# Graph attention over four graphs a core: loads on one queue, the first graph turned by halves, and every engine's order changed

## What was changed

All loads but that of `vectors` go out on SyncE's queue, in a new order. The first graph is transposed and emptied by halves of its nodes (`turn_half`, `hT_half_out`), and the projection of a half waits for that half alone. The transposes of graph 0 stand before the first fold. Prelu, mask and exponential of the first inner layer, and the statistics, means and centring, are calls per tile now, so that tiles of different heads can be interleaved. The three self-loop masks that VectorE did for graphs 0 to 2 are GpSimd's. The fillers are 10 and 4 products, where they were 10, 3 and 2. VectorE takes other PSUM banks' contents than before (`TURNS_BY_VECTOR` and the calls), and the lists of all engines and all bank numbers are new. The diff is cut to its core:

```diff
@@ -20,9 +20,10 @@
 EPS = 1e-5
 BANKS = 8
 BANK_COLUMNS = 512
-
-
-TURNS_BY_VECTOR = {(0, 0), (0, 2), (1, 1), (1, 2), (1, 3), (3, 1)}
+HALVES = (0,)
+
+
+TURNS_BY_VECTOR = {(0, 1), (0, 2), (1, 0), (1, 2), (1, 3), (2, 2), (2, 3), (3, 3)}
 
...
+        def h_turned(n, g, t=T - 1):
+
+            return g + 1 + (0 if n else sum(i < g or (i == g and t == T - 1) for i in HALVES))
 
...
                 else:
                     eng.wait_ge(xl1b_ps, count(g - 2))
-            eng.wait_ge(hT_ps[n], count(g))
+            eng.wait_ge(hT_ps[n], h_turned(n, g))
             relu(eng, hT[n][g % 2][:].rearrange("p c n -> p (c n)"), bank[b][:]).then_inc(hT_ready[n][g], 1)
+
+        def hT_half_out(eng, g, t, b):
+            if g >= 2:
+                eng.wait_ge(wh_ps, count(g - 2, T))
+            eng.wait_ge(hT_ps[0], h_turned(0, g, t))
+            relu(eng, hT[0][g % 2][:, :, t * P:(t + 1) * P], bank[b][:, 0:NN].rearrange("p (c n) -> p c n", c=KC)).then_inc(hT_ready[0][g], 1)
...
@@ -296,18 +291,20 @@
         def _(sp):
             load_x0(sp, 0)
             load_x0(sp, 1)
+            load_wT(sp, 0)
+            load_w(sp, 0)
             load_x(sp, 1)
+            load_adj(sp, 0)
+            load_x(sp, 2)
             load_x(sp, 3)
-            load_adj(sp, 0)
+            load_adj(sp, 1)
             load_wT(sp, 1)
+            load_w(sp, 1)
             load_adj(sp, 2)
-            load_adj(sp, 1)
+            load_adj(sp, 3)
             load_b2(sp)
-            load_x(sp, 2)
-            load_adj(sp, 3)
+            load_wT(sp, 2)
             load_w(sp, 2)
-            load_w(sp, 1)
-            load_wT(sp, 2)
 
 
...
@@ -353,18 +350,21 @@
             more_constants()
             rstd_of(0, 0)
             rstd_of(0, 1)
+            rstd_of(0, 2)
+            far_of(pool, 1)
             far_of(pool, 2)
-            far_of(pool, 1)
-            rstd_of(0, 2)
+            self_loops(pool, 0)
             rstd_of(0, 3)
             rstd_of(1, 0)
+            rstd_of(1, 1)
+            rstd_of(1, 2)
+            self_loops(pool, 1)
+            rstd_of(1, 3)
             add_b2(pool, 0)
+            add_b2(pool, 1)
+            add_b2(pool, 2)
+            self_loops(pool, 2)
             self_loops(pool, 3)
-            rstd_of(1, 1)
-            add_b2(pool, 1)
-            rstd_of(1, 2)
-            add_b2(pool, 2)
-            rstd_of(1, 3)
             add_b2(pool, 3)
 
         @block.scalar
...
-            def prelu_1(g, hd):
+            def prelu_1(g, hd, t):
                 before = ago(g, hd, Y1_SLOTS)
                 if before:
                     act.wait_ge(p1T_ps, count(before[0], H, before[1] + 1))
                 act.wait_ge(src1_in[g], 16)
                 act.wait_ge(cols1_ready, count(g, T))
-                for t in range(T):
-                    act.activation(y1[slot(g, hd, Y1_SLOTS)][:, t, :], src1[g % 2][:, hd, :], ACT.Prelu,
-                                   bias=cols1[g][:, 1, hd, t:t + 1], alpha=SLOPE).then_inc(y1_ready, 1)
-
-            def exp_1(g, hd):
+                act.activation(y1[slot(g, hd, Y1_SLOTS)][:, t, :], src1[g % 2][:, hd, :], ACT.Prelu,
+                               bias=cols1[g][:, 1, hd, t:t + 1], alpha=SLOPE).then_inc(y1_ready, 1)
+
+            def exp_1(g, hd, t):
                 y = y1[slot(g, hd, Y1_SLOTS)]
-                for t in range(T):
-                    act.wait_ge(s1_ready, count(g * H + hd, T, t + 1))
-                    act.activation(y[:, t, :], y[:, t, :], ACT.Exp, bias=shift1[g][:, hd, t:t + 1], scale=-1.0,
-                                   accum_out=den1[g][:, hd, t:t + 1]).then_inc(p1_ready, 1)
+                act.wait_ge(s1_ready, count(g * H + hd, T, t + 1))
+                act.activation(y[:, t, :], y[:, t, :], ACT.Exp, bias=shift1[g][:, hd, t:t + 1], scale=-1.0,
+                               accum_out=den1[g][:, hd, t:t + 1]).then_inc(p1_ready, 1)
...
             load_vec(act)
-            load_wT(act, 0)
-            load_w(act, 0)
-            hT_out(act, 0, 0, 1)
-            prelu_0(0, 0, 5)
-            prelu_0(0, 1, 5)
...
+            hT_half_out(act, 0, 0, 0)
+            hT_half_out(act, 0, 1, 1)
+            hT_out(act, 0, 1, 5)
+            prelu_0(0, 0, 6)
+            prelu_0(0, 1, 6)
             exp_0(0, 0)
             exp_0(0, 1)
-            wh_out(act, 0, 0, 2)
-            wh_out(act, 0, 1, 3)
-            hp_out(0, 1)
-            prelu_0(1, 0, 4)
-            prelu_0(1, 1, 4)
-            hT_out(act, 0, 2, 5)
-            hT_out(act, 0, 3, 2)
+            wh_out(act, 0, 0, 3)
+            wh_out(act, 0, 1, 4)
+            prelu_0(1, 0, 5)
+            prelu_0(1, 1, 5)
+            hT_out(act, 0, 2, 1)
             exp_0(1, 0)
             exp_0(1, 1)
...
-                    else:
-                        dve.wait_ge(*((x_first, 16) if (g, t) == (0, 0) else (x_in[g], 16)))
-                    dve.bn_stats(stats[n][g][:, t, :], x_sb[g][:, t, :]).then_inc(stats_ready[n], 1)
-
-            def mean_of(n, g):
-                hold(dve, stats_ready[n], count(g, T), held_dve)
-                for t in range(T):
-                    dve.bn_aggr(mv[n][g][:, t, :], stats[n][g][:, t, :]).then_inc(mv_ready[n], 1)
+            def stats_of(n, g, t):
+                if n == 1:
+                    dve.wait_ge(x1_ready[g], 1)
+                else:
+                    dve.wait_ge(*((x_first, 16) if (g, t) == (0, 0) else (x_in[g], 16)))
+                dve.bn_stats(stats[n][g][:, t, :], x_sb[g][:, t, :]).then_inc(stats_ready[n], 1)
+
+            def mean_of(n, g, t):
+                hold(dve, stats_ready[n], count(g, T, t + 1), held_dve)
+                dve.bn_aggr(mv[n][g][:, t, :], stats[n][g][:, t, :]).then_inc(mv_ready[n], 1)
+
+            def centre(n, g, t):
+                if g >= 2:
+                    dve.wait_ge(hT_ps[n], h_turned(n, g - 2))
+                hold(dve, mv_ready[n], count(g, T, t + 1), held_dve)
+                dve.tensor_scalar(h[n][g % 2][:, t, :], x_sb[g][:, t, :], mv[n][g][:, t, 0:1], None,
+                                  ALU.subtract).then_inc(centred[g], 1)
 
...
-            stats_of(0, 0)
-            mean_of(0, 0)
-            centre(dve, 0, 0)
-            wa_out(0, 0)
-            stats_of(0, 1)
-            mean_of(0, 1)
-            centre(dve, 0, 1)
+            stats_of(0, 0, 0)
+            stats_of(0, 0, 1)
+            mean_of(0, 0, 0)
+            mean_of(0, 0, 1)
+            centre(0, 0, 0)
+            centre(0, 0, 1)
+            wa_out(0, 2)
+            stats_of(0, 1, 0)
+            stats_of(0, 1, 1)
+            mean_of(0, 1, 0)
+            mean_of(0, 1, 1)
+            centre(0, 1, 0)
+            centre(0, 1, 1)
+            stats_of(0, 2, 0)
+            cols_0(0, 3, 4)
...
+            clamp(3, 3)
+            elu(3, 3, 6)
             masked_2(2, 0)
+            lower_2(dve, 2, 0)
             masked_2(2, 1)
-            clamp(3, 2)
-            recip_2(1, 0, 4)
-            result(1, 0, 4)
-            elu(3, 2, 7)
-            lower_2(dve, 2, 0)
...
+            def turn_half(g, t, b, *before):
+                if (g, t) == (0, 0):
+                    pe.wait_ge(const_ready, 1)
+                free(before)
+                pe.wait_ge(centred[g], t + 1)
+                for c in range(KC):
+                    last = turn(bank[b][:, c * P:(c + 1) * P], h[0][g % 2][:, t, c * P:(c + 1) * P])
+                last.then_inc(hT_ps[0], 1)
+
             def spread(dst, col):
                 for t in range(T):
                     last = turn(dst[:, t * P:(t + 1) * P], col(t).to_broadcast([P, P]))
                 return last
 
             def project(dst, n, g, t, columns):
-                pe.wait_ge(hT_ready[n][g], 1)
+                pe.wait_ge(hT_ready[n][g], t + 1 if n == 0 and g in HALVES else 1)
                 for c in range(KC):
                     last = pe.matmul(dst, hT[n][g % 2][:, c, t * P:(t + 1) * P], w[n][:, c, columns], start=(c == 0), stop=(c == KC - 1))
...
             keep_busy(7, 10)
-            fold(0, 0, 0)
-            fold(0, 1, 0)
-            turn_h(0, 0, 1)
-            keep_busy(0, 3, (wa_ready, 1))
-            wh_tile(0, 0, 2)
-            wh_tile(0, 1, 3)
...
+            turn_half(0, 0, 0)
+            turn_half(0, 1, 1)
+            fold(0, 0, 2)
+            fold(0, 1, 2)
+            keep_busy(7, 4)
+            wh_tile(0, 0, 3)
+            wh_tile(0, 1, 4)
+            turn_h(0, 1, 5)
+            spread_0(0, 6)
             wh_tile(1, 0, 7)
-            wh_tile(1, 1, 0, (wa_ready, 1))
-            fold(1, 1, 6)
-            hp(0, 1, (hT_ready[0][0], 1))
-            spread_0(1, 4, (hT_ready[0][1], 1))
-            turn_h(0, 2, 5, (y0_ready, 2))
-            turn_h(0, 3, 2, (cols0_ready, 2), (wh_ready[0], 1))
-            keep_busy(1, 2, (pos_ready, 1))
...
+            spread_2(2, 3, (xl2_ready[2], 1))
+            xl2_head(3, 0, 1, 0, (xl2_ready[2], 2), (p1T_by_dve, 8))
+            xl2_head(3, 1, 1, 0)
```

(336 more changed lines are left out.)

425 lines of the change are left out of this document (113 added, 312 removed).

## The program it belongs to

```python
h = relu(layernorm(x))                       # layer 0
Wh = h @ W
e = leaky(Wh @ a1 [:, None] + Wh @ a2 [None, :]); e = where(adj > 0, e, -9e15)
x = x + leaky(softmax(e, axis=1) @ Wh)
h = relu(layernorm(x))                       # layer 1, mask = adj or diagonal
h = elu(gat(h, mask, W1, att_src1, att_dst1, b1))      # 4 heads of 128, concatenated
x = x + gat(h, mask, W2, att_src2, att_dst2, b2)       # 1 head of 256
```

## Baseline

| | before |
|---|---|
| time, median of 3 | 102.79 us (102.53 to 103.56) |
| span of the profiled execution | 100.5 us (slowest of 8 cores; the fastest 98.7) |
| TensorE busy | 93.6 us |
| VectorE busy | 75.2 us |
| ScalarE busy | 68.1 us |
| GpSimd busy | 19.6 us |
| granted TensorE clock | 1.000 on the slowest core |

### One profiled run, no edit

One profiled execution on the slowest core, in us unless ns is written; L12 is line 12 of the kernel. 1 busy time (PEld: TensorE's weight loads), 2 busy tenths in 40 slices (PEclk: granted clock), 3 DMA queues, 4 the chain that ended last, 5 costly groups with the idle time before them and its releaser, 6 DMA issues.

```text
span 100.5 us, 1852 instructions; the slowest of 8 cores (98.7 to 100.5 us)
## 1 busy us (share of the span) xinstructions
PE 93.6 (93%) x474; PEld 75.9 (76%) x475; DVE 75.2 (75%) x303; ACT 68.1 (68%) x198; POOL 19.6 (20%) x34
## 2 busy tenths in 40 slices
PE   6959999979999999989999999999999999998970
PEld 2247779858878996858888889888778888886550
DVE  0146246898686898889899999999989878970751
ACT  0402017293677999999599999998999968525410
POOL 4014494428200750520800000000000000000000
PEclk9999999999999999999999999999999999999999
DMA  2999999920004100070006000060000100111033
GB/s 55 156 245 343 308 282 192 257 101 0 7 2 152 57 3 0 2 202 13 3 2 197 11 0 0 2 194 24 3 0 0 52 0 0 52 59 52 0 104 104
DMA packets 4889, 8.13 MB, mean 81 GB/s; under 512 B 624, under 2 KB 2832, under 8 KB 4880
## 3 DMA queue, kind: packets, MB, share of 16 engines
q1 hardware_dynamic: 4320, 7.49, 25.9%
q10 hardware_dynamic: 560, 0.53, 2.2%
HBM read 6.96 MB, written 1.06 MB: 80 GB/s over the span
## 4 chain that ended last, share of the span: by engine, by line
PE 72%; DVE 8%; ACT 7%; DMA 5%; issue 4%; ACTq 0%; DVEq 0%
PE bank L903 16%; PE bank L973 14%; PE bank L962 13%; PE bank L861 12%; PE bank L996 7%; PE bank L925 5%; DMA w0T_raw<-w0T 5%; ACT y L398 2%; DVE y L630 2%; PE bank L882 2%; PE bank L880 2%; PE bank L867 1%; ACT pos L388 1%; ACT y L405 1%; ACT hT L149 1%
## 5 line engine op out<-in xcount | busy, mean ns | idle before, releaser
L903 PE MATMUL bank<-w_sb,hT 128*128 128x258 f32 (+2 forms) x96 | 24.6, 404 | 0.5 <-ACT hT L149 0.5
L903 PEld LDWEIGHTS bank<-w_sb,hT 128*128 128x128 f32 x96 | 18.7, 202 | 4.0 <-issue 0.9
L405 ACT ACTIVATE y<-y,shift 128x256 f32<-128x256 f32 x32 | 15.9, 508 | 0.0
L973 PE MATMUL bank<-w_sb,h2T 128*128 128x258 f32 x64 | 15.9, 383 | 0.0
L962 PE MATMUL bank<-p1T,xl 128*128 128x256 f32 x64 | 15.8, 382 | 0.0
L398 ACT ACTIVATE y<-src,cols 128x256 f32<-128x256 f32 x32 | 14.1, 508 | 0.0
L973 PEld LDWEIGHTS bank<-w_sb,h2T 128*128 128x128 f32 x64 | 11.8, 190 | 1.7 <-issue 0.2
L962 PEld LDWEIGHTS bank<-p1T,xl 128*128 128x128 f32 x64 | 11.5, 190 | 1.9 <-issue 0.6
L619 DVE CUSTOM_DVE_ANT_0 y<-y,far 128x256 f32<-128x256 f32 x32 | 12.7, 443 | 0.0
L861 PE MATMUL bank<-ident,y 128*128 128x128 f32 x80 | 11.9, 277 | 0.6 <-DVE y L630 0.6
L861 PEld LDWEIGHTS bank<-ident,y 128*128 128x128 f32 x80 | 9.4, 141 | 3.4 <-DVE y L630 1.7
(11 more groups left out here) (63 smaller groups left out, 138.4 us busy)
## 6 DMA issues: line engine op xcount, KB each, us to landing
src<-columns SPq DMA_DIRECT2D x4, 512.0 KB, 3.8
adj_sb<-adj SPq DMA_DIRECT2D x4, 256.0 KB, 8.8
w_sb<-w SPq DMA_DIRECT2D x2, 512.0 KB, 12.3
out<-x_sb SPq DMA_DIRECT2D x8, 128.0 KB, 1.7
x_sb<-x SPq DMA_DIRECT2D x3, 256.0 KB, 6.6
w1T_raw<-w1T SPq DMA_DIRECT2D x1, 512.0 KB, 8.4
w2T_raw<-w2T SPq DMA_DIRECT2D x1, 512.0 KB, 13.1
x_sb<-x SPq DMA_DIRECT2D x2, 128.0 KB, 3.6
```

What stands on the lines that cost most here:

```text
L405: act.activation(y[:, t, :], y[:, t, :], ACT.Exp, bias=shift1[g][:, hd, t:t + 1], scale=-1.0, accum_out=den1[g][:, hd, t:t + 1]).then_inc( ...
L903: last = pe.matmul(dst, hT[n][g % 2][:, c, t * P:(t + 1) * P], w[n][:, c, columns], start=(c == 0), stop=(c == KC - 1))
L973: last = pe.matmul(bank[b][:, 0:2 + D], h2T[g % 2][:, hd, t * P:(t + 1) * P], w[2][:, hd, :], start=(hd == 0), stop=(hd == H - 1))
```

## Timing with the edit

New time over old: 1.0106, so slower.

The changed kernel takes 103.96 us (median of 21 runs, 103.09 to 107.31), the kernel before 103.56 us beside it (median of 21 runs). The ratio is 1.0106, with a 95% interval of 1.0068 to 1.0144: the change makes the kernel about 1% slower.

The account below looks back on a forecast made before the run. TensorE was taken to bound the kernel, busy 93.6 us of a 100.5 us span. Gains of 0.3 (start), 0.9 (fillers) and 0.3 us (holes, net) sum to 1.5 us, giving 101.3 us, range 99.6 to 102.8.

Parts of the forecast that it names:

- the start: First 10 us: earlier loads start the first projection at about 10.2 us, not 10.29; 0.1 to 0.4 us gained, 0.3 taken.
- two fillers: TensorE at 21 us: the two filler products there go, gaining 0.9 us.
- the holes: TensorE's holes, 0.6 us in 20 to 30 us and 0.6 in 30 to 50: may close or move; 0.3 us net gain.
- TensorE was to go on at about 5.6 us: At the start: TensorE resumes then, a little over 1 us after x[0]'s second half lands at about 4.5 us.
- four fillers: Before the first projection: four filler products that wait for nothing take 1.8 us, at 0.44 us each.
- the fold: On TensorE before the first projection, after four transposes: it takes 1.87 us.
- the end of the kernel: Last projection to store keeps its form; VectorE's graph 2 second-layer masks may cost some tenths, taken in the net.
- lack of slack: VectorE and ScalarE are nearly full from 50 to 70 us, so a new order has little slack there.
- The strongest way to slower: Between 25 and 60 us TensorE waits for late tiles, 0.3 us some ten times: 3 us lost, about 104.6 us.

## Afterwards

### Why the prediction was wrong

The forecast was 101.3 us against 102.79, so 1.4% faster; measured was a ratio of 1.0106 (1.0068 to 1.0144), 1% slower, at 103.96 us, above the range of 99.6 to 102.8. The sum was 0.3 us for the start, 0.9 for two fillers and 0.3 for the holes.

**The main cause.** The change put three of GpSimd's additions of b2 in a row. Beside them VectorE's steps from SBUF to SBUF stretch (these sizes on six of the eight cores): two scales from 0.60 to 2.18 us and a mask from 0.42 to 1.48 us, 2.6 us in 4.0. TensorE then waits for VectorE: it idles 1.4 to 2.9 us between 45 and 55 us on every core, where it never idled before. With the additions left out and all else of the change kept, that hole is gone on all cores and the kernel takes 0.9745 (0.9562 to 0.9929) of the time before. With all four additions kept but spread out again it takes 0.9956 (0.9894 to 1.0018), and the mean span of a core is 99.0 us, against 100.0 with the row and 100.2 in the kernel before. With the additions moved to about 65 us the hole is gone from its place, and one of 0.5 to 1.1 us stands beside them. The kernel before, with its additions put in a row, gets holes of 0.9 us in all where it had none. So the row turns a gain of 1.2 us of mean span into one of 0.2.

**The start: right in sign, much too small.** The prediction gave it 0.3 us, from a first projection that starts at 10.2 us in place of 10.29. Over the eight cores the mean start went from 9.14 to 8.13 us and the mean length from 3.19 to 2.13 us, so the first projection ends 2.1 us earlier (12.33 less 10.26, rounded). Three terms of the working were mis-sized. TensorE was to go on at about 5.6 us and did so at 5.0 in the mean; four fillers were put at 1.8 us and took 1.03; the fold was put at 1.87 us, from core 0 of the kernel before, and took 1.05, as on core 1 before. And the clock was left out: in the kernel before five of the eight cores idled 1.1 to 1.4 us between 5 and 10 us, their granted clock read 0.50, the lower level of 1.2 GHz, from 9 to 10 us, and the first projection took 2.8 to 3.6 us. Idling alone does not settle it: core 4 idled 2.3 us there, kept its clock of 1.00 and took 2.01 us. In the changed kernel six of eight cores idle 0.0 to 0.8 us there, and seven of eight take 1.9 to 2.0 us. On four cores 0.5 to 1.2 us of it is given back at once: TensorE waits at 11 us for columns that stand behind the statistics of a late x[2] in VectorE's list.

**The fillers: right in sign, too large.** The two products that are gone were put at 0.9 us, 0.44 us each, which is the mean of the ten at the start of core 0 (4.42 us). Where they stood they took 0.60 us together, core 1 of the kernel before:

```profile
19.34 0.60 PE L867 MATMUL bank<-const-bfloat16-1.0 128*128 128x512 bf16 x2
```

From 20 to 30 us six of eight cores are without a hole.

**The holes: the step that failed.** The prediction took the new orders and the end of the kernel together as a gain of 0.3 us net from closed holes. The holes grew instead: TensorE idles 1.4 to 2.9 us more from 45 to 60 us on every core. The prediction weighed the lists of TensorE, ScalarE and VectorE and said nothing of GpSimd's, where the row of additions stands. Yet the trace of the kernel before held the warning, at a single addition, core 3 (count, then shortest, median and longest in ns):

```profile
L619 DVE CUSTOM_DVE_ANT_0 y<-y,far x32: 411/418/989, 34.5 to 78.1; 128x256 f32<-128x256 f32 x32
```

A full VectorE was seen (19.66 of 20 us from 50 to 70 us) and rightly called a lack of slack. The strongest way to slower was put at the right place, 25 to 60 us, with tiles that come too late, but as ten small waits from the order of ScalarE and VectorE, where it was mainly one stretch of VectorE. That its 104.6 us lies near the measured time is luck.

**What the loss does to the metric.** The mean span of a core over several runs is 100.0 us after and about 100.2 before: what the start gains, the middle gives back. The metric goes by the slowest core, but its span did not rise either: in the mean of the runs it is 101.7 us after (15 runs) and 101.7 before (10 runs, taken beside the experiments). What differs there is the rest of the time, outside the span of the slowest core: 2.1 to 2.2 us in all 21 runs of the changed kernel, 1.7 to 1.8 us in the 20 runs of the kernel before taken beside the experiments. No view shows what fills it, and it may not belong to the kernel: beside its first profile the kernel before took at least 102.53 us, with a slowest span of 100.5. So the row explains where the gain in span went, and why 0.2 us less of mean span comes out as about 1% more time, and not as the same time, stays open.

The clock is no sure part of it. In the profiled execution the granted clock falls in the middle on the two cores with the longest idle time (2.87 and 2.92 us), and the kernel without the additions has no such fall between 12 and 90 us in its profile. But with the old loads under the new orders one core idled 2.82 us at a time near 57 us and kept a clock of 1.00, while two others, behind holes of 2.2 us, fell to 0.55 and 0.62 in the mean of 2 us. Nor are low clocks more frequent after the change: 59 of 120 core spans have a mean clock under 0.99, where 48 of 80 had one before. Cores with a mean clock of about 0.98 have spans of 100.8 us in the mean after and 99.9 before, those under 0.975 have 101.5 and 101.3, those at 1.00 have 99.1 and 99.8.

The Trainium skill, "SBUF — State Buffer", section "SBUF: two separate sides", says of the port pair that VectorE and GpSimd share that it is "an exclusive lock, not a bandwidth split", taken by VectorE's steps in a 2-port mode or with two SBUF inputs. The traces agree as far as they show it: masks (two inputs in SBUF) stretch by up to 1.1 us and a pair of scales (SBUF to SBUF) by 1.6 us, the length of an addition being 1.27, while a step that reads PSUM beside the row kept its 0.47 us. That the scales run in a 2-port mode no run here shows. The section also says that the step which starts first keeps the pair and the other waits, whichever engine it is on; GpSimd's fourth addition, 2.73 us on six cores, fits that, though what held it was not isolated.

### What to carry to other kernels

An engine that is idle 80% of the time can still cost time, through what it shares with a full one: in a new plan, lay GpSimd's long SBUF steps beside VectorE's timeline, look for stretched durations (maximum against median) in the old trace, and keep such steps apart and out of the places where VectorE is full. When loads or fillers at the start change, take durations from several cores, as one core may have run at the lower clock. And a list that takes work of a later graph first ties the kernel to the order of its loads: under the old loads the new lists cost 7.5%.

### What the hardware showed that I had not expected

- Beside three additions in a row, 1.3 us each, three steps of VectorE (two scales and a mask) took 3.66 us in place of 1.02: one step seems to get through between two additions, and the next one waits again. The last single addition of the kernel before cost one step 0.57 us (0.989 less 0.418), and an addition that started together with a mask cost it 1.1 us (1.54 less 0.41).
- On core 0 of the kernel before the granted clock reads 1.00 from 0 to 20 us, but its fold took 1.87 us against 1.05 and its first projection 3.44 us against 1.91 to 2.01 on cores at full rate. Core 7 reads the same, with 1.86 and 3.65 us. The durations, not the clock column, showed the low rate there.
- In one execution of the changed kernel the same exchange through DRAM lands 3.4 to 3.9 us after its issue on four cores, and 4.5 to 4.8 us on the other four (the median of each core's four loads).
